# A new order of loads and norms at the head of the first attention, and a router with fewer dependent steps

## The edit

Loads: x comes in four pieces that are now interleaved with Mq and the constants on SyncE's queue; the identity matrix, Mk and Mv go over ScalarE's queue, each part with a semaphore of its own. Twenty small matmuls on zeros run before the first transpose. Norms of chunks 0 to 3 are made before the first step, and those of chunks 4 to 7 four steps ahead instead of two. Staging is done in the first step of each batch, also in the first three. In the router, pairs of operations are fused, the region's base is put into the running counts once, and the fillers between its matmuls behind the last batch are gone.

```diff
         @block.sync
-            for g in range(4):
+            def load_x(g):
                 sp.dma_start(x[:, 4 * g:4 * g + 4, :], x_view[:, 4 * g:4 * g + 4, :]).then_inc(x_loaded[g], 16)
-            sp.dma_start(cst[:, :], cst_in).then_inc(loaded, 16)
+            load_x(0)
             sp.dma_start(Mq[:, :], Mq_in).then_inc(loaded, 16)
-            sp.dma_start(Mk[:, :], Mk_in).then_inc(loaded, 16)
-            sp.dma_start(Mv[:, :], Mv_in).then_inc(loaded, 16)
+            load_x(1)
+            sp.dma_start(cst[:, P:NCST], cst_in[:, P:NCST]).then_inc(cst_loaded, 16)
+            load_x(2)
+            load_x(3)
...
         @block.vector    # route_logits
-                chain.link(dve.tensor_tensor(cand[:, :, :], lg[:, :, :], lmb, ALU.is_equal))
-                chain.link(dve.tensor_tensor(cand[:, :, :], cand[:, :, :],
-                                             const("order").unsqueeze(1).to_broadcast([P, 2, NE]), ALU.mult))
+                for u in range(2):
+                    last = dve.scalar_tensor_tensor(out=cand[:, u, :], in0=lg[:, u, :], scalar=lmax[:, u:u + 1],
+                                                    in1=const("order"), op0=ALU.is_equal, op1=ALU.mult)
+                chain.link(last)
...
+                dve.scalar_tensor_tensor(out=met[:, :], in0=onehot[:, 0, :], scalar=1.0, in1=onehot[:, 1, :],
+                                         op0=ALU.mult, op1=ALU.mult, accum_out=both[:, 1:2]).then_inc(f["chain2"], 1)
...
         # route_places
-                chain.link(dve.tensor_tensor(place[:, 0, :], bank[:, 2 * NE:3 * NE], const("region"), ALU.add))
-                chain.link(dve.tensor_tensor(place[:, 1, :], place[:, 0, :], onehot[:, 0, :], ALU.add))
-                chain.link(dve.tensor_tensor(mine[:, :, :], place[:, :, :], onehot[:, :, :], ALU.mult))
-                chain.link(dve.tensor_reduce(pos_f[:, :], mine[:, :, :], AX.X, ALU.add))
-                last = dve.tensor_copy(pos[:, bass.ds(c * 2, 2)], pos_f[:, :])
-                if not own(2 * n + 1, c):
-                    last = dve.tensor_copy(posb[:, p, :], pos_f[:, :])
+                for u in range(2):
+                    last = dve.scalar_tensor_tensor(out=mine[:, u, :], in0=bank[:, 2 * NE:3 * NE], scalar=1.0,
+                                                    in1=onehot[:, u, :], op0=ALU.mult, op1=ALU.mult,
+                                                    accum_out=pos_f[:, u:u + 1])
+                chain.link(last)
+                last = dve.tensor_tensor(pos[:, bass.ds(c * 2, 2)] if own(2 * n + 1, c) else posb[:, p, :],
+                                         pos_f[:, :], both[:, :], ALU.add)
...
         # the start of VectorE's program
-            a_norm(-1)
-            dve.wait_ge(x_loaded[0], 16)
-            norm_stats(0, 1, 1)
+            a_stats(0)
+            a_stats(1)
             norm_apply(0, 0, 0)
-            dve.wait_ge(x_loaded[1], 16)
-            norm_stats(0, 2, 0)
+            a_stats(2)
             norm_apply(0, 1, 1)
+            a_stats(3)
+            norm_apply(0, 2, 0)
+            a_stats(4)
+            norm_apply(0, 3, 1)
...
         # a_step of VectorE
-                if isinstance(b, int) and 4 * b + hp + 2 < B:
-                    if 4 * b + hp + 3 < B:
-                        dve.wait_ge(x_loaded[(4 * b + hp + 3) // 2], 16)
-                        norm_stats(0, 4 * b + hp + 3, (hp + 3) % 2)
-                    norm_apply(0, 4 * b + hp + 2, hp % 2)
+                if isinstance(b, int) and 4 * b + hp + 4 < B:
+                    if 4 * b + hp + 5 < B:
+                        a_stats(4 * b + hp + 5)
+                    norm_apply(0, 4 * b + hp + 4, hp % 2)
...
         @block.scalar
+            act.dma_start(cst[:, 0:P], cst_in[:, 0:P]).then_inc(ident_loaded, 16)
+            act.dma_start(Mk[:, :], Mk_in).then_inc(loaded, 16)
+            act.dma_start(Mv[:, :], Mv_in).then_inc(loaded, 16)
...
         @block.gpsimd    # a_batch
-                    if hp == (3 if isinstance(b, int) and b < 3 else 0) and ahead:
+                    if hp == 0 and ahead:
...
         @block.tensor
-            pe.wait_ge(loaded, 64)
+            pe.wait_ge(pool_const, 1)
+            for _ in range(20):
+                pe.matmul(S4[:, 0, 0:P], zeros[:, :], zeros[:, :], start=True, stop=True)
+            pe.wait_ge(ident_loaded, 16)
             norm_transpose(0, 0, 0, pb[2])
             norm_transpose(0, 1, 1, pb[3])
...
         # a_step of TensorE
-                if isinstance(b, int) and 4 * b + hp + 2 < B:
-                    norm_transpose(0, 4 * b + hp + 2, hp % 2, pb[3])
+                if isinstance(b, int) and 4 <= 4 * b + hp + 3 < B:
+                    norm_transpose(0, 4 * b + hp + 3, (hp + 1) % 2, pb[3])

             pe.wait_ge(pool_const, 5)
+            pe.wait_ge(loaded, 48)
             for i in range(3):
                 a_project(0, 0, i, i > 0)
+            norm_transpose(0, 2, 0, pb[2])
+            norm_transpose(0, 3, 1, pb[3])
+            pe.wait_ge(cst_loaded, 16)
...
         # behind the last batch
             logits(0, 6, 0, pb[3])
-            keep_busy(2, 0)
             ranks(0, 6, pb[3])
-            keep_busy(1, 0)
             pe.wait_ge(norm[1]["xnT"], 7)
             norm_transpose(1, 7, 1, pb[1])
             pe.wait_ge(ffn[0]["pos"], 7)
             logits(0, 7, 1, pb[3])
-            keep_busy(2, 0)
             ranks(0, 7, pb[3])
-            keep_busy(1, 0)
             totals(0)
             keep_busy(8, 0)
```

More of the change, by code:

```diff
@@ L133, in build @@
         tiles = sb("tiles", [P, 4, NE])
-        place = sb("place", [P, 2, NE])
+        both = sb("both", [P, 2])
+        met = sb("met", [P, NE])
         mine = sb("mine", [P, 2, NE])
@@ L195, in build @@
         loaded = sem("loaded")
+        ident_loaded = sem("ident_loaded")
+        cst_loaded = sem("cst_loaded")
         x_loaded = [sem(f"x_loaded{g}") for g in range(4)]
@@ L201, in build @@
             norm.append({k: sem(f"n{n}_{k}") for k in
-                         ("stats", "go", "mv", "vareps", "rstd", "xn", "xt", "xnT")})
+                         ("stats", "mv", "vareps", "rstd", "xn", "xt", "xnT")})
         a_xb = sem("a_xb")
@@ L219, in build @@
             ffn.append({k: sem(f"f{n}_{k}") for k in
-                        ("logits", "chain", "chain1", "chain2", "exp", "counts", "rank", "totals", "pos", "go",
+                        ("logits", "chain", "chain1", "chain2", "exp", "counts", "rank", "totals", "pos",
                          "table", "padded", "scat0", "scat1",
@@ L232, in build @@
         pool_const = sem("pool_const")
+        dve_goes = sem("dve_goes")
+        pool_goes = sem("pool_goes")
         copied = sem("copied")
@@ L427, in norm_stats @@
                 dve.wait_ge(s["stats"], c * 2 + 2)
-                dve.sem_inc(s["go"], 1)
+                dve.sem_inc(dve_goes, 1)
                 for u in range(2):
@@ L460, in route_logits @@
                 chain = Chain(dve, f["chain1"])
-                chain.restart(c * 7)
+                chain.restart(c * 6)
                 dve.wait_ge(f["logits"], c + 1)
@@ L474, in route_logits @@
                                              cmax[:, :].unsqueeze(2).to_broadcast([P, 2, NE]), ALU.is_equal))
-                assert chain.k == 7
+                assert chain.k == 6
                 dve.tensor_tensor(pair[:, :], onehot[:, 0, :], onehot[:, 1, :], ALU.add).then_inc(f["counts"], 1)
+                dve.scalar_tensor_tensor(out=met[:, :], in0=onehot[:, 0, :], scalar=1.0, in1=onehot[:, 1, :],
+                                         op0=ALU.mult, op1=ALU.mult, accum_out=both[:, 1:2]).then_inc(f["chain2"], 1)
             def route_places(n, c, p, bank):
@@ L482, in route_places @@
                 chain = Chain(dve, f["chain2"])
-                chain.restart(c * 5)
+                chain.restart(c * 3)
+                chain.k = 1
                 dve.wait_ge(f["rank"], c + 1)
-                chain.link(dve.tensor_tensor(place[:, 0, :], bank[:, 2 * NE:3 * NE], const("region"), ALU.add))
-                chain.link(dve.tensor_tensor(place[:, 1, :], place[:, 0, :], onehot[:, 0, :], ALU.add))
-                chain.link(dve.tensor_tensor(mine[:, :, :], place[:, :, :], onehot[:, :, :], ALU.mult))
-                chain.link(dve.tensor_reduce(pos_f[:, :], mine[:, :, :], AX.X, ALU.add))
-                last = dve.tensor_copy(pos[:, bass.ds(c * 2, 2)], pos_f[:, :])
-                if not own(2 * n + 1, c):
-                    last = dve.tensor_copy(posb[:, p, :], pos_f[:, :])
+                for u in range(2):
[5 more added lines that the diff above has]
+                                         pos_f[:, :], both[:, :], ALU.add)
                 last.then_inc(f["pos"], 1)
                 chain.link(dve.tensor_tensor(sofar[:, :], sofar[:, :], pair[:, :], ALU.add))
-                assert chain.k == 5
+                assert chain.k == 3
             def router_first(n, h):
```

(62 more changed lines are left out.)

## What the kernel has to compute

```python
def attn_a(x, Mq, Mk, Mv):                      # 8 heads, key size 64
    q = (x @ Mq).reshape(B, H, C, K); k = (x @ Mk).reshape(B, H, C, K)
    v = (x @ Mv).reshape(B, H, C, V)
    scores = jnp.einsum('bhqk,bhck->bhqc', q, k).reshape(B * H, C, C)
    att = jax.nn.softmax(scores / jnp.sqrt(jnp.float32(K)), axis=1)
    return jnp.einsum('bqhc,bhcd->bqhd', att.reshape(B, C, H, C), v).reshape(B, C, H * V)

def ffn(x, w_gate, b_gate, W1, b1, W2, b2):     # 8 experts, one per token
    logits = x_flat @ w_gate + b_gate
    probs = jax.nn.softmax(logits, axis=-1)
    route_p, route_idx = jnp.max(probs, axis=-1), jnp.argmax(probs, axis=-1)
    h = jax.nn.relu(jnp.einsum('nd,edm->enm', x_flat, W1) + b1[:, None, :])
    y = jnp.einsum('enm,emd->end', h, W2) + b2[:, None, :]
    return (y[route_idx, jnp.arange(n)] * route_p[:, None]).reshape(b, t, d)

x = x + attn_a(_layernorm(x), Mq, Mk, Mv)
x = x + ffn(_layernorm(x), ...)
x = x + attn_b(_layernorm(x), ...)              # 16 heads, rotary, paged mask
x = x + ffn(_layernorm(x), ...)
```

## Where the time went without the edit

| what | value |
|---|---|
| median time of 3 runs (lowest, highest) | 523.39 us (522.45, 526.88) |
| the profiled execution, its span | 528.96 us, 527.1 us |
| busy over the span: TensorE, VectorE, ScalarE, GpSimd | 82%, 61%, 46%, 41% |
| chain that ended last: TensorE, VectorE, issue, DMA | 50%, 20%, 9%, 7% |
| granted TensorE clock, 18.6 to 30 us | 1.00 |
| granted TensorE clock, 40 to 44, 44 to 48, 48 to 52 us | 0.63, 0.79, 0.78 |
| granted TensorE clock, 52 to 76 us | 1.00 |
| granted TensorE clock, 160 to 170, 170 to 176, 176 to 178 us | 0.50, 0.50, 0.98 |
| zero fill of the scatter's target: size, issued, landed after | 8768 KB, at 32.06 us, 33.9 us |
| filler matmuls (L1255) on the chain at 163.25 us | 1.05 us |
| first DMA read of an expert tile issued | 175.42 us |

### Its profile

The page is one execution under the profiler, slowest core; times in us unless marked ns, Lnnn a source line. Parts: engine busy times, 40 slices in busy tenths (PEclk is TensorE's granted clock), DMA queues, the critical chain, the costliest instruction groups (busy, mean ns, idle before and its releaser), DMA issues.

```text
span 527.1 us, 15377 instructions
## 1 busy us (share of the span) xinstructions
PE 430.1 (82%) x5094; PEld 341.6 (65%) x5095; DVE 323.5 (61%) x1153; ACT 241.4 (46%) x575; POOL 217.1 (41%) x313
## 2 busy tenths in 40 slices
PE   1858879999759899996867899999898877988990
PEld 1736667777547789984535567667566655688980
DVE  2554567888854555528764686585877756545553
ACT  1364663656630355501134567567656440155540
POOL 4042334545562444424366156246351344223441
PEclk9987999999975899999587999999999999599996
DMA  7899900000000121220000000000000000011215
GB/s 247 271 222 295 270 2 8 8 10 10 11 22 11 35 62 60 60 88 19 0 2 1 1 1 2 1 0 0 0 1 4 11 26 27 25 52 53 63 52 169
DMA packets 43298, 29.05 MB, mean 55 GB/s; under 512 B 7184, under 2 KB 39312, under 8 KB 43120
## 3 DMA queue, kind: packets, MB, share of 16 engines
q1 hardware_dynamic: 37488, 21.69, 14.7%
q0 software_dynamic: 2496, 5.13, 2.8%
q10 hardware_dynamic: 3264, 1.57, 1.0%
HBM read 13.23 MB, written 15.16 MB: 54 GB/s over the span
## 4 chain that ended last, share of the span: by engine, by line
PE 50%; DVE 20%; issue 9%; DMA 7%; ACT 6%; POOL 2%; DVEq 2%; SPq 1%; another core or an unknown queue 1%; POOLq 0%; ACTq 0%
PE S L1412 6%; PE bank L1422 5%; PE bank L1279 4%; ACT E L990 3%; PE S L1499 3%; PE S L1255 3%; PE S L1320 3%; PE bank L1452 3%; PE S L1500 3%; DVE nmax L529 3%; PE bank L1512 2%; DMA xg<-rows 2%; PE bank L1475 2%; PE bank L1228 2%; DVE stat L426 2%
## 5 line engine op out<-in xcount | busy, mean ns | idle before, releaser
L897 ACT ACTIVATE E<-S,nmax 128x256 f32<-128x256 f32 x128 | 58.9, 474 | 49.9 <-DVE nmax L529 45.9
L1130 POOL DMA_INDIRECT slots<-yo,token x46 | 44.0, 957 | 70.3 <-DVE yo L684 52.3
L1087 POOL TENSOR_TENSOR vs<-Va,rden 128x512 f32<-128x512 f32 x32 | 33.3, 1040 | 68.1 <-DVE rden L566 52.9
L990 ACT ACTIVATE E<-S 128x1536 f32<-128x1536 f32 x32 | 46.4, 1450 | 24.5 <-PE S L1503 24.5
L1412 PE MATMUL S<-xgT,W1s 128*128 128x128 f32 x368 | 51.3, 282 | 1.4 <-DVE xgT L670 1.3
L744 DVE TENSOR_REDUCE nm<-bank 128x2 f32<-128x512 f32 x64 | 41.1, 683 | 15.3 <-PE bank L1475 15.3
L1422 PE MATMUL bank<-W,hT 128*128 x368 | 48.8, 276 | 0.2
L529 DVE TENSOR_REDUCE nmax<-S 128x4 f32<-128x1024 f32 x32 | 39.0, 1218 | 15.8 <-PE S L1320 14.9
L952 ACT ACTIVATE hT<-S,b 128x128 f32<-128x128 f32 x92 | 28.8, 363 | 41.6 <-PE S L1412 38.7
L1412 PEld LDWEIGHTS S<-xgT,W1s 128*128 128x128 f32 x368 | 44.5, 191 | 4.7 <-issue 2.2
L1255 PE MATMUL S<-cst 128*128 128x256 f32 x132 | 47.1, 511 | 0.0
(11 more groups left out here) (179 smaller groups left out, 999.4 us busy)
## 6 DMA issues: line engine op xcount, KB each, us to landing
rows<-zeros SPq DMA_DIRECT2D x1, 8768.0 KB, 33.9
xg<-rows SPq DMA_DIRECT2D x46, 64.5 KB
W<-in_L_ffn_W SPq DMA_DIRECT2D x1, 2048.0 KB, 10.4
x<-in_L_attn_a_x SPq DMA_DIRECT2D x4, 256.0 KB, 3.7
yg<-in_select SPq DMA_DIRECT2D x1, 1024.0 KB, 9.5
yg<-slots SPq DMA_DIRECT2D x8, 128.0 KB, 3.5
yg<-slots ACTq DMA_DIRECT2D x8, 128.0 KB, 3.7
slots<-yo,token POOLq DMA_INDIRECT x46
```

The source lines that it names most:

```text
L897: last = act.activation(E[:, hp, h, c, :], S[hp % 2][:, h, c * T:(c + 1) * T], ACT.Exp, bias=nmax[:, hp, k:k + 1], accum_out=den[:, hp, k: ...
L990: act.activation(Eb[:, q % 2, :, :], S4[:, 0:3, :], ACT.Exp, scale=SCALE_B).then_inc(bs["exp"], 1)
L1087: pool.tensor_tensor(vs[:, q, :, :, :], v, r, ALU.mult).then_inc(a_vs, 1)
L1130: pool.indirect_dma_start(out=y_dram, out_offset=bass.IndirectOffsetOnAxis(token[:, turn_at, :], 0), in_=yo[:, turn_at % 2, :], in_offset=None
```

## On the chip

New time over old: 0.9563, so faster.

The changed kernel takes 499.69 us (median of 4 runs, 498.59 to 503.97) beside 522.92 us of the kernel before on the same chip: a ratio of 0.9563, with a 95% interval of 0.952 to 0.9606. By the ratio that is 22.9 us faster. One execution of a later kernel (507.94 us, with the late staging) fell in a slower state of the chip and is left out of its ratio.

The account below looks back on a forecast made before the run. Where the change acts, waits, not engine work, were taken to bound the kernel. Head 18.5 us less 6 gives 12.5, plus router 1.5 and 0.5, less 1: 523.4 - 13.5 = 509.9 us; predicted 510, 503 to 518 in 8 of 10 cases.

Parts of the forecast that it names:

- the 6 us taken off: Head of first attention: deduction for early norms costing 0.5 us or more a step and GpSimd waiting for the zero fill.
- The start: Before the first attention: the new order of loads lets the first projection begin about 3.5 us earlier.
- The steps: First scores to second batch's third-step final product: 36.0 us would become 24 us at the steady pace, 12 us gained.
- the steady pace: First attention, 101.72 to 131.09 us: two batches in 29.4 us, 3.67 us a step, used to measure the steps.
- the ceiling: Head of first attention: at most 18.5 us, from 3.5 for loads, 12 for steps and 3 for late staging.
- The early staging: First attention, 69.36 to 101.72 us: 32.4 us against 29.4 for the late staging, so 3 us to gain.
- The router: Router behind the last batch 1.5 us, from fillers and fewer links; second router 0.5 us.
- 1 us off for new waits: Whole kernel: 1 us deducted from the 14.5 us sum for new waits.
- The other side: TensorE at half clock into first expert tiles, zero fill takes back the rest: ends at 527 us; no separate chance given.

## Afterwards

### Why the prediction was wrong: direction right, size too small

The forecast was 510 us, 13.5 us faster, in a range of 503 to 518 us; the kernel took 499.69 us, 22.9 us faster. The step that failed is the 6 us taken off the gain at the head of the first attention. The main cause of the gain is what was forecast: TensorE's waits for normalised rows, and the half clock behind them, are gone. With the norms put ahead alone, on the kernel before, it was 9.3 us faster, its second batch's final product came 11.9 us earlier, and the scores of the sixth step took 1.14 us where they had taken 2.02.

In the traces the gain grows like this: 4.2 us at the first scores, 15.7 at the second batch's final product, 18.8 at the fifth's, 20.9 at the seventh's, 21.6 at the last, and 23.2 at the first read of an expert tile.

**The start, forecast at 3.5 us: right in size.** The first scores moved from 18.61 to 14.38 us, 4.2 us. Of these, 2.9 us are the earlier transposes; besides, the first projection, right behind the small matmuls on zeros, took 1.97 us where it had taken 3.68, which was not counted. No run leaves the matmuls on zeros out alone. With the old loads put back the first scores were at 18.13 us, and the last final product was still 3.1 us late, so the shift holds through the attention; in time it was 0.3%, which the intervals cannot tell from nothing.

**The steps, 12 us at most by the steady pace: nearly all of it came.** From the first scores to the final product in the second batch it was 36.0 us; with all parts it is 24.5 us (14.38 to 38.88), where the steady pace of a batch in the loop had given 24. The six waits for normalised rows were 9.9 us of that stretch, and the matmuls behind them took 4.8 us more than at full clock (summed over their rows); in their place the changed kernel has two pauses of together 2.0 us and 1.6 us of half clock behind the second. The pace taken for the ceiling was that of loop batches, which carry the router; the first batches do not. With the zero fill moved behind the twelfth scores the stretch was shorter still, 22.1 us, and the next batch took 12.3 us, where the pace had 14.7.

**The 6 us taken off: this is the step that failed.** It was said that the early norms cost VectorE and TensorE time in each step, and that GpSimd would stand still ahead of the loop until the zero fill landed at about 66 us. The fill lands at 63.0 us in the changed kernel, and GpSimd's idle time there is one of 0.65 us, ahead of staging at 63.82 us. Nothing was lost to it, but little room is left: GpSimd's work ahead of that staging ends at 63.18 us. Counted without the deduction the head was 18.5 us, and at the fifth batch's final product the changed kernel is 18.8 us earlier. With the old router behind the new head it is 17.3 us there, 20.0 us at the first read of an expert tile, and 16.4 us in time (ratio 0.9689), where 12.5 had been counted. The traffic does cost something, in a way that was not thought of: TensorE stops 0.4 to 2.0 us in the middle of runs of matmuls. With the fill moved behind the twelfth scores these pauses were gone from 36 us on, and the thirteenth scores came 6.3 us earlier; 3.4 us of that are the three pauses, and most of the rest lies ahead of 36 us, where a pause was shorter and the clock stayed full. The pace of the loop thus understated what could be gained in batches that have no router, and the pauses took the kernel back to about that pace.

**The early staging, forecast at 3 us: not shown as its own.** The stretch it was counted for, from the third to the fifth batch's final product, did shorten by 2.5 us, from 32.4 to 29.9. But with the late staging back in it was 30.2 us, and the kernel had a ratio of 0.9522 beside 0.9563, which is no loss. The waits for the staged rows came back with 4.1 us, but the pauses of TensorE shrank in turn, from 5.3 to 2.8 us. Taking out one part understates it here: undoing the norms costs 5.4 us (give or take 3.6), the loads 1.5 us, the staging nothing, while the head together is worth 16.4 us. The three cover for each other: a kernel that comes later pauses less under the zero fill, and with old norms or old loads it kept its full clock in the last two batches, 23.7 us instead of 25.6.

**The router, 2 us, and 1 us off for new waits: too small as well, but by how much is open.** With the old router and its fillers put back the ratio went from 0.9563 to 0.9689, so by time they are worth 6.6 us; the two intervals do not overlap, but the size is only known to some 3.7 us. The traces place 3.3 us of it: 2.1 in the first attention, where two batches in the loop take 27.3 us instead of 28.3, and 1.2 in the second attention. The final product had waited there for the end of the old router's last step (3.0 us in four waits before, none now). The rest stays open: behind the first attention two profiled kernels with the same code there, the changed one and that with the old norms, differ by 5.4 us. The forecast had looked at the stretch behind the last batch. From the last final product to the first read of an expert tile it took 18.1 us before and takes 16.5 now, but it takes 16.7 with the old router and its fillers too, so the 1.6 us gained there are not the router's; a norm moved behind the last reciprocal, which that kernel keeps, may be the cause. Without the fillers TensorE waits instead, 4.1 us in three waits for the router's counts.

**The other side, 527 us through half clock: came only in small part.** The granted clock falls earlier than before, to 0.50 from 120 to 125 us, where it was 1.00, and to 0.56 from 130 to 145 us, and it stays at 0.50 until 152 us. The last two batches take 25.6 us by it, where kernels that kept 1.00 up to 130 us took 23.7, so 1.9 us are lost. But it is back at 1.00 in the expert tiles, which take 57.5 us as against 57.7 before. The Trainium skill, in "TensorE: Matmul & The Clock Gate", section "HAM oscillation — how this bites in real kernels", says that waits between short runs of matmuls make TensorE fall back to half rate; its example has DMA waits of about 3 to 5 us. This case's trace agrees for the stretch of 40 to 44 us, and with shorter waits: 0.63 before, behind waits of up to 2.31 us, and 1.00 after.

### What to carry to other kernels

A wait of one to two microseconds ahead of each run of matmuls can cost more than itself, since the matmuls behind it may run at half clock; look at their lengths beside those of the same line elsewhere. Take a ceiling from a stretch that does the same work, and take a deduction off it only for a wait whose end a row shows to come too late. When several parts act on one stretch, undo each and also make the largest alone: at the first read of an expert tile the norms cost 4.4 us when they were taken out and gave 12.2 us when they alone were put in.

### What the runs showed of the hardware

TensorE paused in the middle of runs of equal matmuls (0.89 us after 13 of 32, 2.03 us after 11 of 32) while the DMA share was over 1 at 339 to 347 GB/s, with no semaphore to wait for. The pauses lie 125 to 127 matmuls apart, or twice that. With the same instructions and the traffic moved away (4 GB/s) it did not pause once in 16 us. In the same traffic a kernel that reached those places later, with waits of its own, paused 0.30 and 0.33 us.

TensorE's granted clock was 0.57 to 0.79 in stretches between 40 and 52 us, in two kernels, behind several waits of 0.9 to 2.3 us that stood between runs of matmuls of 2 to 6 us. It was 1.00 from 40 to 52 us once the waits were gone, with nothing else changed than the norms.
